# A new order of the instruction lists of all five engines in a gated attention kernel

### What is the reference?

```python
xn = layernorm(x)                                    # x: (4, 1024, 128)
k, q, v = W_K xn, W_Q xn, W_V xn                     # 16 heads of 64
attn = softmax(causal(k^T q) / 8);  z = attn v
s = W_O z
g = silu(relu(xn W1 + b1) W2 + b2)                   # 128 -> 512 -> 128
return x + s * g
```

### What was edited?

The lists of all engines are set anew for the same steps; none is added and none left out. On VectorE the moments of all four quarters stand in a row, and both halves are scaled and normalised after that. On TensorE the output products O.0 to O.5 stand ahead of PV.6, and both `LL` ahead of PV.7; O.6 stands after PV.7. The scores of pair 4 (S.4.0 to S.4.2) stand ahead of PV.3, and those of pair 5 (S.5.0 to S.5.2) ahead of the last projections. The semaphores `r_out` and `sums_in` become two each, one for even and one for odd pairs, and RB.2 and later also wait for the read of the same rows two pairs before. The diff, cut to these parts:

```diff
 "pe":
-        "D.0 D.1 X.0 D.2 D.3 D.4 F.0 X.1 F.1 F.2 K.0.0 Q.0 W1.3 W1.2 V.0.2 B.0.0 B.0.1 W1.0 K.0.1 W1.1 K.2.1 K.1.1 V.1.3",
+        "D.0 D.1 D.2 D.3 X.0 X.1 D.4 F.0 K.0.0 Q.0 K.0.1 W1.3 B.0.0 K.1.1 V.0.2 B.0.1 B.0.2 F.1 K.1.0 V.0.0 V.1.3",
...
-        "B.5.0 S.3.4 S.3.5 B.5.1 L.1 L.2 K.6.1 K.6.0 Q.6 V.2.1 B.5.2 B.5.3 PV.3.1 PV.3.2 PV.3.3 B.5.4 S.4.0 S.4.1 S.4.2",
-        "B.5.5 PV.3.4 PV.3.5 S.4.3 B.6.0 S.4.4 S.4.5 B.6.1 V.3.1 Q.7 K.7.0 V.3.2 K.7.1 V.2.3 V.3.0 V.2.0 V.3.3 B.6.2",
-        "B.6.3 PV.4.0 PV.4.1 B.6.4 B.6.5 S.5.0 PV.4.2 L.3 B.7.0 S.5.1 S.5.2 S.5.3 S.5.4 B.7.1 S.5.5 L.4 B.7.2 B.7.3",
+        "PV.2.1 PV.2.2 B.5.0 B.5.1 K.6.0 V.2.0 V.2.3 K.6.1 Q.6 V.2.2 B.5.2 S.4.0 S.4.1 S.4.2 B.5.3 PV.2.3 PV.2.4",
+        "PV.2.5 B.5.4 S.4.3 S.4.4 B.5.5 L.2 L.3 S.4.5 B.6.0 B.6.1 PV.3.0 PV.3.1 PV.3.2 B.6.2 S.5.0 S.5.1 S.5.2 B.6.3",
+        "PV.3.3 PV.3.4 PV.3.5 B.6.4 B.6.5 Q.7 V.3.3 V.2.1 K.7.0 V.3.1 K.7.1 V.3.0 V.3.2 S.5.3 B.7.0 S.5.4 S.5.5 B.7.1",
...
-        "S.7.0 S.7.1 S.7.2 S.7.3 L.5 PV.6.0 PV.6.1 PV.6.2 PV.6.3 PV.6.4 PV.6.5 L.6 S.7.4 S.7.5 PV.7.0 PV.7.1 PV.7.2",
-        "PV.7.3 LL.0 PV.7.4 PV.7.5 LL.1 O.0 O.1 O.2 O.3 O.4 O.5 O.6 LO.0 LO.1",
+        "S.6.5 PV.5.0 PV.5.1 PV.5.2 PV.5.3 PV.5.4 PV.5.5 S.7.0 S.7.1 S.7.2 S.7.3 S.7.4 S.7.5 L.6 O.0 O.1 O.2 O.3 O.4",
+        "O.5 PV.6.0 PV.6.1 PV.6.2 PV.6.3 PV.6.4 LL.0 PV.6.5 LL.1 PV.7.0 PV.7.1 PV.7.2 PV.7.3 PV.7.4 PV.7.5 O.6 LO.0",
+        "LO.1",
 "act":
-        "DV.0 NN.0 DV.1 X.0 NN.1 W1S X.1 WS.0 K.0.0 WS.1 Q.0 W1.3 W1.2 V.0.2 W1.0 K.0.1 W1.1 K.2.1 K.1.1 V.1.3 K.1.0",
+        "DV.0 DV.1 NN.0 NN.1 X.0 X.1 W1S WS.0 K.0.0 Q.0 K.0.1 W1.3 WS.1 K.1.1 V.0.2 K.1.0 V.0.0 V.1.3 W1.2 Q.1 K.2.0",
 "dve":
-        "MO.0 MO.1 VA.0 NA.0 NB.0 MO.2 MO.3 VA.1 NA.1 NB.1 X.0 X.1 K.0.0 Q.0 B.0.0 B.0.1 K.0.1 K.2.1 K.1.1 B.0.2 W1S",
+        "MO.0 MO.1 MO.2 VA.0 MO.3 VA.1 NA.0 NA.1 NB.0 NB.1 X.0 X.1 K.0.0 Q.0 W1S K.0.1 B.0.0 K.1.1 B.0.1 B.0.2 K.1.0",
...
-        "M.3.4 B.5.4 M.3.5 B.5.5 B.6.0 B.6.1 Q.7 M.4.0 M.4.1 M.4.2 M.4.3 RR.2 T.5 K.7.0 M.4.4 K.7.1 M.4.5 B.6.2 B.6.3",
+        "K.6.0 K.6.1 Q.6 B.5.2 RR.1 M.4.0 B.5.3 B.5.4 M.4.1 M.4.2 B.5.5 M.4.3 T.5 M.4.4 RR.2 B.6.0 B.6.1 B.6.2 B.6.3",
 "pool":
-        "A.3.3 A.3.4 A.3.5 Z.1 A.4.1 A.4.2 A.4.3 A.4.4 A.4.5 Z.2 A.5.1 A.5.2 A.5.3 A.5.4 A.5.5 A.6.1 A.6.2 A.6.3 Z.3",
-        "A.6.4 A.6.5 A.7.1 A.7.2 A.7.3 Z.4 Z.5 Z.6",
+        "A.2.5 A.3.1 A.3.2 Z.0 A.3.3 A.3.4 A.3.5 A.4.1 A.4.2 A.4.3 Z.1 Z.2 A.4.4 A.4.5 A.5.1 A.5.2 A.5.3 A.5.4 A.5.5",
+        "A.6.1 A.6.2 Z.3 A.6.3 A.6.4 A.6.5 Z.4 A.7.1 Z.5 A.7.2 A.7.3 Z.6",
```

More of the change, by code:

```diff
@@ L46 @@
     "pe": [
[12 rows of a table removed]
[13 rows of a table added]
     ],
     "act": [
[7 rows of a table removed]
[7 rows of a table added]
     ],
     "dve": [
[9 rows of a table removed]
[9 rows of a table added]
     ],
     "pool": [
[3 rows of a table removed]
[3 rows of a table added]
     ],
     "sp": [
-        "RA.0 RB.0 RC.0 RA.1 RB.1 RC.1 RA.2 RB.2 RC.2 RA.3 RB.3 RC.3 RA.4 RB.4 RC.4 RA.5 RB.5 RC.5 RA.6 RB.6 RC.6",
+        "RA.0 RB.0 RC.0 RA.1 RB.1 RC.1 RA.2 RB.2 RA.3 RC.2 RB.3 RA.4 RC.3 RA.5 RB.4 RC.4 RB.5 RC.5 RA.6 RB.6 RC.6",
     ],
@@ L298, in attention_gated_by_ffn @@
         summing = sem("summing")
-        r_out = sem("r_out")
+        r_out = [sem(f"r_out{i}") for i in (0, 1)]
         r_in = [sem(f"r_in{i}") for i in (0, 1)]
-        sums_in = sem("sums_in")
+        sums_in = [sem(f"sums_in{i}") for i in (0, 1)]
         recip_done = sem("recip_done")
@@ L382, in _ @@
                     sp.wait_ge(sums_free, p + 1)
-                    sp.dma_start(recip[p % 2][:, :], sums_wide[p % 2][0:P:32, :]).then_inc(sums_in, 16)
+                    sp.dma_start(recip[p % 2][:, :], sums_wide[p % 2][0:P:32, :])\
+                      .then_inc(sums_in[p % 2], 16)
                 if e[0] == "RB":
@@ L386, in _ @@
                     sp.wait_ge(recip_done, p + 1)
+                    if p >= 2:
+                        sp.wait_ge(r_in[p % 2], 32 * (p // 2))
                     sp.dma_start(recip_rows[p % 2].rearrange("h (m c) -> (h m) c", m=P // 2), recip[p % 2][:, :])\
-                      .then_inc(r_out, 16)
+                      .then_inc(r_out[p % 2], 16)
                 if e[0] == "RC":
                     p = e[1]
-                    sp.wait_ge(r_out, 16 * (p + 1))
+                    sp.wait_ge(r_out[p % 2], 16 * (p // 2 + 1))
                     if p < 2:
@@ L783, in _ @@
                     if p > 1:
-                        act.wait_ge(sums_in, 16 * (p - 1))
+                        act.wait_ge(sums_in[p % 2], 16 * (p // 2))
                     copy(sums_wide[p % 2][:, :], bank_of(("L", p))[:, 0:HALF]).then_inc(sums_free, 1)
@@ L930, in _ @@
                     p = e[1]
-                    dve.wait_ge(sums_in, 16 * (p + 1))
+                    dve.wait_ge(sums_in[p % 2], 16 * (p // 2 + 1))
                     nc.vector.reciprocal(recip[p % 2][:, :], recip[p % 2][:, :]).then_inc(recip_done, 1)
```

### What does the profiler show before the change?

How to read it: one execution, slowest core, us unless ns; L and a number is a source line. 1 busy time by engine, 2 the same in 40 slices (tenths; PEclk the granted TensorE clock), 3 DMA queues, 4 the chain that set the end, 5 groups by cost and what they waited for, 6 DMA issues and landing times.

```text
span 151.8 us, 3260 instructions; the slowest of 8 cores (150.9 to 152.0 us)
## 1 busy us (share of the span) xinstructions
PE 145.5 (96%) x1188; PEld 104.1 (69%) x1188; DVE 107.5 (71%) x285; ACT 98.6 (65%) x189; POOL 88.7 (58%) x87
## 2 busy tenths in 40 slices
PE   6998999999999999999999999999999999999981
PEld 4886887576857667873777679884768596586440
DVE  1864798169799874998895877589786524953743
ACT  3397768985794898698455976597688799050000
POOL 7347000000399699207996797099999999995330
PEclk9999999999999999999999999999999999999998
DMA  4998100000000000000010012002000031104202
GB/s 144 178 284 284 51 0 6 2 0 0 4 0 0 4 0 0 4 0 1 24 51 4 1 43 33 0 18 52 8 0 0 5 70 40 36 1 71 69 2 69
DMA packets 5371, 5.93 MB, mean 39 GB/s; under 512 B 2412, under 2 KB 3436, under 8 KB 5356
## 3 DMA queue, kind: packets, MB, share of 16 engines
q1 hardware_dynamic: 5068, 5.47, 14.2%
q10 hardware_dynamic: 288, 0.26, 0.5%
HBM read 5.41 MB, written 0.29 MB: 38 GB/s over the span
## 4 chain that ended last, share of the span: by engine, by line
PE 61%; POOL 24%; DMA 6%; issue 3%; DVE 2%; SPq 2%; ACT 1%; POOLq 0%; DVEq 0%; ACTq 0%
POOL acc L458 16%; PE pair L610 16%; PE z_ps L626 11%; PE pair L585 7%; DMA early<-wqkv 6%; POOL acc L452 5%; PE pair L481 4%; PE pair L648 4%; PE pair L486 3%; PE pair L490 3%; PE pair L572 2%; PE pair L550 2%; POOL early L466 2%; PE pair L551 2%; PE pair L552 2%
## 5 line engine op out<-in xcount | busy, mean ns | idle before, releaser
L458 POOL TENSOR_TENSOR acc<-acc,prob 128x768 f32<-128x768 f32 (+5 forms) x44 | 52.5, 1193 | 6.1 <-DVE prob L915 1.1
L765 ACT ACTIVATE prob<-pair 128x896 f32<-128x896 f32 (+4 forms) x48 | 37.2, 812 | 14.7 <-PE pair L610 14.1
L626 PE MATMUL z_ps<-prob,vals 128*64 128x256 f32 (+7 forms) x240 | 32.5, 406 | 0.0
L626 PEld LDWEIGHTS z_ps<-prob,vals 128*64 128x64 f32 x240 | 15.2, 136 | 15.1 <-issue 10.2
L451 POOL COPY acc<-prob 128x128 f32<-128x128 f32 x8 | 2.3, 290 | 39.4 <-DVE prob L915 30.6
L897 DVE TENSOR_REDUCE part_max<-pair 128x2 f32<-128x1024 f32 x16 | 19.4, 1223 | 6.7 <-PE pair L585 6.4
L915 DVE SCALAR_TENSOR_TENSOR prob<-prob,seen_ps 128x128 f32<-128x128 f32 (+1 forms) x56 | 15.4, 298 | 10.2 <-ACT prob L765 10.2
L890 DVE CUSTOM_DVE_ANT_0 pair<-pair,consts_sb,part_max 128x256 f32<-128x256 f32 (+1 forms) x32 | 18.4, 623 | 4.4 <-PE pair L585 4.4
L686 ACT ACTIVATE less_max<-turned 4x128 fp32r<-4x128 f32 x64 | 19.6, 306 | 1.8 <-DVE turned L970 1.0
L610 PE MATMUL pair<-q_hi,k_hi 64*128 64x448 f32 (+7 forms) x128 | 20.5, 313 | 0.0
L610 PE MATMUL pair<-q_hi,k_lo 64*128 64x448 f32 (+7 forms) x128 | 20.4, 311 | 0.0
(11 more groups left out here) (103 smaller groups left out, 254.0 us busy)
## 6 DMA issues: line engine op xcount, KB each, us to landing
tokens<-recip_rows SPq DMA_DIRECT2D x14, 128.0 KB, 3.1
early<-wqkv SPq DMA_DIRECT2D x3, 384.0 KB, 9.2
wo_sb<-wo SPq DMA_DIRECT2D x1, 512.0 KB, 8.2
tokens<-x ACTq DMA_DIRECT2D x2, 128.0 KB, 3.0
tokens<-x SPq DMA_DIRECT2D x2, 128.0 KB, 2.8
early<-w SPq DMA_DIRECT2D x1, 256.0 KB, 5.7
early<-wqkv SPq DMA_DIRECT2D x1, 256.0 KB, 6.4
w_sb<-w SPq DMA_DIRECT2D x1, 256.0 KB, 8.6
```

Of the source, the lines that this page charges most:

```text
L458: nc.gpsimd.tensor_tensor(a[:, :, q0:OWN], a[:, :, q0:OWN], prob[:, slot % RING, :, col:col + queries_of(j)], ALU.add)\
L626: last = mm(bank[lo_half(h), q0 % bank_queries(p):q0 % bank_queries(p) + q1 - q0], vals[(p // 2) % 2][:, j, (p % 2) * P + h * DH:(p % 2) * ...
L765: nc.scalar.activation(prob[:, slot % RING, :, 0:width], pair_of(e)[:, :, 0:width], ACT.Exp)\
```

### What were the times without the change?

| what | before |
|---|---|
| measured time, median of 3 (lowest to highest) | 153.7 us (153.49 to 154.52) |
| the profiled execution's own time | 153.85 us |
| its span on the slowest core | 151.8 us |
| busy: TensorE products / VectorE / ScalarE / GpSimd | 145.5 / 107.5 / 98.6 / 88.7 us |
| chain that ended last | TensorE 61%, GpSimd 24%, DMA 6% |
| granted clock of the cores | 0.994 to 1.0 |

### What did the forecast say?

TensorE was taken to bound the kernel at full clock. Gains of 0.5 us (head) and 1.0 (end), less a few tenths of new waits, gave 153.7 - 1.3 = 152.4 us, between 150.8 and 154.3 in 8 of 10 cases.

### Did it help?

Change in run time: +12.1%.

The changed kernel took 172.2 us (median of 6 executions, 171.81 to 172.71) where the kernel before took 153.81 us on the same chip (153.05 to 154.52 in 6 executions): a ratio of 1.1214, interval 1.1164 to 1.1263. It is 12% slower, not 1% faster.

The account below looks back on a forecast made before the run.

Parts of the forecast that it names:

- TensorE is the limit, at full granted clock, and so time can only come from its gaps.: Mid-kernel, TensorE is busy 145.5 of 151.8 us; only its gaps at head, end and late VectorE and GpSimd hand-backs can shrink.
- the 1.3 us that the closed gaps were to give: Whole kernel: 0.5 us at the start plus 1.0 at the finish, less a few tenths of new waits.
- The head, 0.5 us.: Kernel start: all moments in a row bring the first weight product from 10.45 to near 9.7 us; 0.7 at most, 0.5 likely.
- The end, 1.0 us.: Kernel end: scoring pair 4 earlier and moving output products ahead of PV.6 close two TensorE waits, about 1.0 us.
- the 0.50 us: Kernel end: TensorE's wait for a sum of GpSimd ahead of the last sums, expected to close.
- The 0.72 us at the last output products: Kernel end: TensorE's wait for the last scaled z, expected to close as that z is scaled under PV.7.
- The strongest way to the other side: Output products: O.5 needs Z.5, behind A.7.1 on GpSimd; if late, TensorE stands some 2 us, 155.2 us with other waits.

### Why was the prediction wrong?

The main cause of the 172.2 us is the granted clock of TensorE. TensorE bounds this kernel, and in each of the six executions two to four of the four pairs of cores fell from a granted clock of 1.0 to 0.81; in the profiled execution that came near 13 us and lasted to the end. Fallen cores spanned about 170 us, cores of the same execution with a full clock 150.0 to 150.4 us.

It is the new order that makes the falls frequent: the changed kernel fell in 15 of 20 executions, and the kernel before in none of the 31 that ran beside its last 14 (in an earlier series without the changed kernel it fell in 9 of 19). What the experiments show of the how is that TensorE's unbroken work near the start is needed for it. With the changed kernel and a single wait of 0.78 us put near 11 us, no execution of 8 fell (155.71 us), while the changed kernel beside it fell in 3 of 4. With only the new head put on the kernel before, TensorE waits 0.46 to 0.49 us near 11 us, and no execution of 10 fell (153.96 us); with one product (K.0.1) moved into that gap, 8 executions of 10 fell (173.68 us). What is not shown is why the kernel before falls so seldom: in its profiled execution five of eight cores had only 0.00 to 0.04 us of gap in the same stretch.

Point by point:

- **"TensorE is the limit, at full granted clock, and so time can only come from its gaps."** That TensorE is the limit held. The step that failed is the one after it: the sum took the clock for a constant, at no cost, and a gap for pure loss. The lower clock cost about 20 us a core (170.0 against 150.2 us), against the 1.3 us that the closed gaps were to give.
- **The head, 0.5 us.** The median start of the first weight product went from 9.92 to 9.47 us in the first measurement, 0.45 us. That it fits the term is in part luck. In an execution of the same kernel with the clock kept the median was 9.78 us. Counted from the core's first moments, the median was 6.32 us before and 5.53, 5.74 and 6.31 us in three executions of the change, so the gain goes from 0.8 us to nothing. The sum left out that the last quarters of x may not have landed in time. With all moments in a row VectorE waits for them, on five of the eight cores of the execution with 6.31 us for 0.27 to 2.19 us, where the old order had work on the first half to do. The worst of them, core 5:

```profile
3.12 0.87 DVE L814 BATCH_NORM_STATS2 stats<-tokens 128x6 f32<-128x128 f32 x4 [1.72 <-DMA tokens<-x]
6.19 0.49 DVE L814 BATCH_NORM_STATS2 stats<-tokens 128x6 f32<-128x128 f32 x2 [2.19 <-DMA tokens<-x]
```

- With the new head alone the kernel took 153.96 us, ratio 1.0017: TensorE then waited 0.46 us for GpSimd's low part of W1.
- **The end, 1.0 us.** This missed even with the clock kept. Of the two waits read from the slowest core, the 0.50 us was one of TensorE's weight loads alone, under products that ran on. The products of that core before stood for only 0.05 us there, so there was nothing to gain:

```profile
136.51 0.60 PE L626 MATMUL pair<-prob,vals 128*64 128x256 f32 x4
...
137.16 0.65 PE L666 MATMUL pair<-acc,ones 128*64 128x256 f32 x4
```

- The 0.72 us at the last output products is gone, and so is the like wait of 0.5 to 0.7 us for VectorE's last z on the other cores. But a new one stands at the sum over partitions of pair 6 (L.6), which now comes ahead of the output products, on six of eight cores, 0.2 to 1.3 us. In an execution of the change at full clock, core 0:

```profile
130.13 0.64 PE L640 MATMUL pair<-acc,ones 128*32 128x256 f32 x8 [1.06 <-POOL acc L462]
```

- So GpSimd was not as far ahead there as I had counted on. From the first weight product to the end of the core's span the median is 141.3 us before and 141.8 us in that execution: the new body saves nothing. With the clock kept, the change took 153.56 to 154.43 us in four executions, ratio 1.0015 (0.9986 to 1.0044), where I had forecast 152.4.
- **The strongest way to the other side** was a new wait of TensorE for GpSimd ahead of the output products, 155.2 us. A wait of that kind exists, by 1 us and at L.6 rather than at O.5, but it is worth a twentieth of the loss. A fall of the clock was not among the cases I gave a chance to.

What stays open: why a gap of half a microsecond holds the clock, and how early and how long it has to be. By count, three kernels with a gap of 0.45 to 0.78 us near 11 us (the kernel before with the new head alone, the change with W1.3 ahead of K.0.1, the change with the one wait) fell in 0 of 22 executions. The kernels without it fell in 8 of 10 (the new head and K.0.1 moved into the gap), 15 of 20 (the change), 6 of 14 (the change with its head undone or with two fillers put back, a gap of 0.23 us only near 15 us) and 9 of 50 (the kernel before). The profiled falls came between 12.8 and 14.1 us, ahead of those late gaps (from 14.7 us on), so these do not explain the middle counts. The counts fit a limit on the load that TensorE may take on, as the peak-current limiter of the Trainium skill ("TensorE: Matmul & The Clock Gate", section "Seeing it yourself") would be, but no run measured current or used other data. Nor was it tried whether the weights' transfers matter, which keep the DMA engines some 0.8 to 1.0 busy until 14 us, or whether the same gap would serve elsewhere. The tendency to fall also changed between series, on one chip number too: the kernel before fell in 9 of 19 executions of the first series and in none of 17 of the third, so it does not go by the chip alone.

### What carries over to other kernels?

When TensorE bounds a kernel on all cores, look at the granted clock of every core over several executions before you count a closed gap as a gain: here an order that left TensorE no gap near the start ran 12% slower, and a single wait of 0.78 us brought it back to within about 1% of the kernel before. Compare how often the clock falls, beside the old kernel on the same chip, and not only the medians. When you close waits at the end of a kernel, follow the engine that caused them, as its wait came back one step earlier. And before you count a wait, look whether TensorE's products stood or only its weight loads.

### What did the runs show of the hardware?

- The fall costs less than the clock says: 1/0.81 is 1.23, while the fallen cores' spans are 1.13 times those of the others (170.0/150.2). The median of the short products with the values (64 to 512 columns) is 437 ns on core 0 and 379 ns on core 6, 1.15 times.

```profile
L630 PE MATMUL z_ps<-prob,vals x240: 240/437/750, 42.8 to 162.0; 128*64 128x256 f32 x16, 128*64 128x192 f32 x16, 128*64 128x128 f32 x16, 128*64 128x64 f32 x16
```

```profile
L630 PE MATMUL z_ps<-prob,vals x240: 219/379/644, 39.5 to 143.2; 128*64 128x256 f32 x16, 128*64 128x192 f32 x16, 128*64 128x128 f32 x16, 128*64 128x64 f32 x16
```
